# Masked attention with residual and normalisation: another order of attentions and items, and the mask row on ScalarE

**Profiler page.** How to read it: one execution, slowest core, us unless ns; L and a number is a source line. 1 busy time by engine, 2 the same in 40 slices (tenths; PEclk the granted TensorE clock), 3 DMA queues, 4 the chain that set the end, 5 groups by cost and what they waited for, 6 DMA issues and landing times.

```text
span 844.8 us, 15279 instructions
## 1 busy us (share of the span) xinstructions
PE 825.4 (98%) x5134; PEld 462.7 (55%) x5134; DVE 748.5 (89%) x1845; ACT 583.9 (69%) x975; POOL 775.5 (92%) x497
## 2 busy tenths in 40 slices
PE   8899999999999999999999999999999999999986
PEld 4344565555655555655555555555565555655543
DVE  5789888899889999899889999889998899889966
ACT  5567767667866778758786678766787667865483
POOL 3399999999999999999999999999999999999694
PEclk9999999999999999999999999999999999999999
DMA  6021130010321005000050001401023000300022
GB/s 206 14 73 40 38 101 26 26 38 14 114 65 35 26 14 174 27 13 26 13 175 26 13 26 38 150 27 38 14 75 102 1 14 14 114 25 1 1 75 74
DMA packets 40556, 44.09 MB, mean 52 GB/s; under 512 B 1953, under 2 KB 36385, under 8 KB 40481
## 3 DMA queue, kind: packets, MB, share of 16 engines
q1 hardware_dynamic: 39936, 42.87, 15.9%
q10 hardware_dynamic: 544, 0.26, 0.1%
HBM read 34.73 MB, written 8.39 MB: 51 GB/s over the span
## 4 chain that ended last, share of the span: by engine, by line
PE 88%; DVE 6%; POOL 2%; ACT 2%; issue 1%; DMA 1%; SPq 0%; DVEq 0%; POOLq 0%; ACTq 0%
PE ot_ps L418 26%; PE ps L400 19%; PE ps L465 11%; PE ps L435 9%; PE ps L406 6%; PE ps L503 6%; PE ps L477 5%; PE ps L495 3%; DVE ps L631 3%; DVE ps L616 2%; PE ps L450 1%; PE ps L441 1%; POOL psums L1001 1%; PE ps L487 1%; DMA adj_u<-in_adj_dram 1%
## 5 line engine op out<-in xcount | busy, mean ns | idle before, releaser
L1001 POOL TENSOR_TENSOR psums<-psums,probs 128x1024 f32<-128x1024 f32 x188 | 448.6, 2386 | 17.9 <-ACT probs L785 6.5
L785 ACT ACTIVATE probs<-ps 128x512 f32<-128x512 f32 x512 | 290.4, 597 | 174.5 <-DVE ps L616 167.6
L631 DVE CUSTOM_DVE_ANT_0 ps<-ps,mask_n 128x512 f32<-128x512 f32 x512 | 342.8, 712 | 58.8 <-PE ps L435 54.3
L616 DVE SCALAR_TENSOR_TENSOR ps<-mask_t,ps 128x512 f32<-128x512 uint8 x512 | 321.9, 696 | 6.1 <-PE ps L406 6.1
L418 PE MATMUL ot_ps<-probs,v_sb 128*64 128x512 f32 x1024 | 247.9, 605 | 0.0
L400 PE MATMUL ps<-staged 64*128 64x512 f32 x1536 | 221.0, 392 | 3.8 <-ACT probs L785 3.0
L400 PEld LDWEIGHTS ps<-staged 64*128 64x128 f32 x1536 | 144.9, 185 | 35.7 <-ACT probs L785 6.4
L418 PEld LDWEIGHTS ot_ps<-probs,v_sb 128*64 128x64 f32 x1024 | 62.2, 136 | 118.3 <-issue 118.2
L435 PE MATMUL ps<-staged 64*128 64x512 f32 x512 | 114.2, 444 | 3.4 <-DVE mx L631 2.2
L406 PE MATMUL ps<-mrow,sel 64*128 64x512 f32 x512 | 102.0, 392 | 0.4 <-DVE mrow L646 0.4
L986 POOL TENSOR_TENSOR staged<-plain,staged 128x512 fp32r<-128x512 f32 x64 | 81.9, 1280 | 10.4 <-ACT plain L831 9.6
(11 more groups left out here) (96 smaller groups left out, 812.6 us busy)
## 6 DMA issues: line engine op xcount, KB each, us to landing
adj_u<-in_adj_dram SPq DMA_DIRECT2D x32, 256.0 KB, 4.3
mask_t<-in_adjt_dram SPq DMA_DIRECT2D x32, 256.0 KB, 4.5
y<-in_x_dram SPq DMA_DIRECT2D x16, 512.0 KB, 4.0
xt_sb<-in_xt_dram SPq DMA_DIRECT2D x15, 512.0 KB, 3.5
out_dram<-y SPq DMA_DIRECT2D x14, 512.0 KB, 3.8
out_dram<-y SPq DMA_DIRECT2D x4, 256.0 KB, 2.3
xt_sb<-in_xt_dram SPq DMA_DIRECT2D x2, 256.0 KB, 3.4
wv<-in_wv_dram SPq DMA_DIRECT2D x1, 256.0 KB, 7.0
```

Source lines behind the costliest of these rows:

```text
L616: nc.vector.scalar_tensor_tensor(out=banks[h][:], in0=mask_t[:, j, f * HALF:(f + 1) * HALF], scalar=-1.0, in1=banks[h][:], op0=ALU.add, op ...
L631: nc.vector.tensor_tensor_reduce(out=banks[h][:], in0=banks[h][:], in1=mask_n[:, i, a * HALF:(a + 1) * HALF], scale=1.0, scalar=-3.0e38, o ...
L785: nc.scalar.activation(probs[n % RING][:, h, a], banks[h][:], ACT.Exp, scale=SCALE * BIG).then_inc(S["p_ready"], 1)
L1001: nc.gpsimd.tensor_tensor(out=psums[:, :, f], in0=psums[:, :, f], in1=both[:, :, a], op=ALU.add).then_inc(S["sum_done"], 1)
```

**Old kernel.**

- time, median of 3 runs: 846.16 us (845.04 to 846.34)
- profiled execution: its own time, its span: 846.64 us, 844.8 us
- TensorE (PE) busy: 825.4 us (98%)
- VectorE (DVE) busy: 748.5 us (89%)
- GpSimd (POOL) busy: 775.5 us (92%)
- ScalarE (ACT) busy: 583.9 us (69%)
- chain of waits, share of the span: PE 88%, DVE 6%, POOL 2%, ACT 2%
- ScalarE copy of 128x512 float32 out of PSUM: 594 ns
- ScalarE activation of 128x4: 205 ns

**Reference program.**

```python
q = split_heads(x @ Wq); k = split_heads(x @ Wk); v = split_heads(x @ Wv)
sim = einsum('bhid,bhjd->bhij', q, k) * 64 ** -0.5
sim = where(adj[:, None], sim, -finfo.max)
attn = softmax(sim, axis=-1)
out = merge_heads(einsum('bhij,bhjd->bhid', attn, v)) @ Wo + bo
x = layernorm(x + out)          # over the last axis, eps 1e-5
```

**Change tried.** The attentions of two blocks now stand together behind every even block (at block 0 those of blocks 6 and 7 of the phase before), and the items stand mostly in pairs behind the odd blocks. The last phase keeps single attentions from block 5 on. `prj_early` is projection 0 (queries, first half) of the phase after next, which now stands in block 7 of the first phase and block 5 of the second; it was projection 0 of the next phase, in block 0. The row sums and the normalisation move by a block, and the transposition of the maxima stands behind the first item (or behind the outputs). ScalarE makes the mask row with four scaled copies of 128 columns, where VectorE made it with one operation of 512. GpSimd's small operations follow the new order.

```diff
@@ -29,45 +29,58 @@
 
 
 
-
+    end = last and pp == 1
     extra = {
-        0: {0: [("prj", 0)], 1: [("prj", 1)], 2: [("prj", 2), ("split", 0)], 3: [("v", 3)], 4: [("prj", 3)], 5: [("o", 0)],
-            6: [("o", 1), ("conv", 0)], 7: [("o", 2), ("split", 1)]},
-        1: {0: [("prj", 0)], 1: [("prj", 1), ("conv", 1)], 2: [("prj", 2)], 3: [("o", 3), ("dev", 0), ("conv", 2)],
-            4: [("prj", 3), ("dev", 1)], 5: [("v", 0), ("scale", 0)], 6: [("v", 1), ("scale", 2), ("scale", 4)],
-            7: [("v", 2), ("scale", 6), ("conv", 3)]},
+        0: {1: [("prj", 1), ("prj", 2)], 2: [("split", 0)], 3: [("v", 2), ("v", 3)], 5: [("o", 0), ("prj", 3)], 6: [("conv", 0)],
+            7: [("o", 1), ("prj_early", 0), ("split", 1)]},
+        1: {0: [("conv", 1)], 1: [("prj", 1), ("prj", 2)], 2: [("dev", 0)], 3: [("o", 2), ("o", 3)], 4: [("conv", 2)],
+            5: [("prj", 3), ("prj_early", 0), ("dev", 1), ("scale", 0)], 6: [("scale", 2), ("conv", 3)],
+            7: [("v", 0), ("v", 1), ("scale", 4), ("scale", 6)]},
     }[pp]
-    after = {0: {6: [("st", 0)]}, 1: {1: [("st", 1), ("st", 2)], 2: [("agg", 0)], 4: [("st", 3), ("agg", 1)]}}[pp]
+    after = {0: {6: [("st", 0)]}, 1: {0: [("st", 1)], 1: [("agg", 0)], 4: [("st", 2), ("st", 3)], 5: [("agg", 1)]}}[pp]
     if first:
 
-        extra = {0: [("prj", 0), ("conv", 3)], 1: [("prj", 1), ("split_w", 0)], 2: [("prj", 2)], 3: [("v", 3)],
-                 4: [("prj", 3), ("split", 0)], 6: [("conv", 0)], 7: [("split", 1)]}
+        extra = {0: [("conv", 3)], 1: [("prj", 0), ("prj", 1), ("prj", 2), ("split_w", 0)], 3: [("v", 3)], 5: [("prj", 3), ("split", 0)],
+                 6: [("conv", 0)], 7: [("prj_early", 0), ("split", 1)]}
         after = {}
-    if last and pp == 1:
-
-        extra = {0: [("o", 3)], 2: [("dev", 0), ("dev", 1)], 4: [("scale", 0), ("scale", 2)], 5: [("scale", 4), ("scale", 6)]}
-        after = {1: [("st", 1), ("st", 2)], 2: [("st", 3), ("agg", 0), ("agg", 1)]}
+    if end:
+
+        extra = {1: [("o", 2), ("o", 3)], 2: [("dev", 0)], 3: [("dev", 1)], 4: [("scale", 0), ("scale", 2)], 5: [("scale", 4), ("scale", 6)]}
+        after = {0: [("st", 1)], 1: [("agg", 0)], 2: [("st", 2), ("st", 3), ("agg", 1)]}
     blocks = []
     for n in range(8):
         order = [("mt", 0), ("max", (-1, 0)), ("max", (-1, 1))] if first and n == 0 else []
-        attention = [("att", n - 1)] if n else [("att_before", 7)]
-        if last and pp == 1 and n == 7:
+        if n == 0:
+            attention = [("att_before", 6), ("att_before", 7)]
+        elif end and n > 4:
+            attention = [("att", n - 1)]
+        else:
+            attention = [("att", n - 2), ("att", n - 1)] if n % 2 == 0 else []
+        if end and n == 7:
             order += [("s", (n, 0)), ("s", (n, 1)), ("norm_own", 0)] + attention
         else:
             order += [("max", (n, 0)), ("s", (n, 0)), ("s", (n, 1)), ("max", (n, 1))]
-            if n == 0 or n == (5 if pp else 4):
+            if n % 4 == row_sums_at(end):
                 order.append(("norm", n // 4))
             order += attention
-            if n % 4 == 3:
-                order.append(("mt", n // 4 + 1))
         if n % 4 == 0:
             order.append(("raw", 0 if n else 1))
         order += after.get(n, [])
-        if n % 4 == 1:
+        if n % 4 == row_sums_at(end):
             order.append(("l", 0 if n > 4 else 1))
-        order += extra.get(n, [])
+        items = extra.get(n, [])
+        if n % 4 == 3 and not (end and n == 7):
+
+            place = max(1, len([kind for kind, _ in items if kind == "o"])) if items else 0
+            items = items[:place] + [("mt", n // 4 + 1)] + items[place:]
+        order += items
         blocks.append(order)
     return blocks
+
+
+def row_sums_at(end):
+
+    return 1 if end else 2
 
 
 ORDERS = [phase_order(0), phase_order(1)]
@@ -97,7 +110,7 @@
 UNITS = ((0, 0), (1, 0), (1, 1), (0, 1))
 
 
-BANKS_OF = {"s": 2, "max": 2, "prj": 1, "mt": 1, "v": 1, "o": 1, "l": 1, "norm": 1, "norm_own": 1}
+BANKS_OF = {"s": 2, "max": 2, "prj": 1, "prj_early": 1, "mt": 1, "v": 1, "o": 1, "l": 1, "norm": 1, "norm_own": 1}
 
 
 class BankRing:
@@ -252,9 +265,11 @@
                 n, a, h = idx
                 return S["max_red"], n_max(*max_of(s, n), a, h)
             if kind == "mt":
-                return S["mrow_done"], n_half(s, idx)
+                return S["mrow_done"], n_half(s, idx) * (T // 2)
             if kind == "prj":
                 return S["prj_out"], n_prj(s + 1, idx)
+            if kind == "prj_early":
+                return S["prj_out"], n_prj(s + 2, idx)
             if kind == "v":
                 return S["v_ready"], n_four(b + 1 if pp else b, idx)
             if kind == "l":
@@ -268,6 +283,8 @@
         def present(kind, idx, pp, first, last):
             if kind == "prj":
                 return not last or pp == 0
+            if kind == "prj_early":
+                return not last
             if kind == "mt":
                 return not (last and pp == 1 and idx == 2)
             if kind == "max":
@@ -400,7 +417,7 @@
                         nc.tensor.matmul(banks[h][:], keys[own, js], queries[own, fs], start=keys is hi[r][1] and queries is hi[r][0],
                                          stop=False)
                 if n % 4 == 0 and a == 0:
-                    pe.wait_ge(S["mrow_done"], n_half(s, f))
+                    pe.wait_ge(S["mrow_done"], n_half(s, f) * (T // 2))
                 for h in range(2):
                     own = slice(h * DH, (h + 1) * DH)
                     nc.tensor.matmul(banks[h][:], sel[own], mrow[own, f], start=False, stop=True).then_inc(S["st_full"], 1)
@@ -535,6 +552,8 @@
                             first_project(1, idx, banks[0])
                         elif kind == "prj":
                             project((s + 1) // 2, (pp + 1) % 2, idx, banks[0])
+                        elif kind == "prj_early":
+                            project(b + 1, pp, idx, banks[0])
                         elif kind == "v" and first and pp == 0:
                             first_values(idx, banks[0])
                         elif kind == "v":
@@ -639,15 +658,6 @@
                     for at in (0, DH):
                         nc.vector.tensor_reduce(m[:, at:at + T], mx[:, 4 * f:4 * f + 4], AX_X, ALU.max).then_inc(S["m_done"], 1)
 
-            def rows(s, f, bank):
-
-                dve.wait_ge(S["mt_full"], n_half(s, f))
-                rows = slice(0, DH + T)
-                nc.vector.tensor_tensor(out=mrow[rows, f % 2].rearrange("p (t q) -> p t q", q=P),
-                                        in0=bank[rows, 0:P].rearrange("p (a q) -> p a q", a=1).to_broadcast([DH + T, T // 2, P]),
-                                        in1=place[rows].to_broadcast([DH + T, T // 2, P]),
-                                        op=ALU.mult).then_inc(S["mrow_done"], 1)
-
             def normalise(s, f, bank):
 
                 if s >= 2:
@@ -704,8 +714,6 @@
                             mask(s, *idx, banks)
                         elif kind == "max":
                             maxima(*max_of(s, idx[0]), idx[1], banks)
-                        elif kind == "mt":
-                            rows(s, idx, banks[0])
                         elif kind == "norm":
                             normalise(s - 1, idx, banks[0])
                         elif kind == "norm_own":
@@ -836,6 +844,14 @@
                 if b > 0:
                     act.wait_ge(S["pv_done"], n_tile(b * 2 - 1, 4 + c))
                 nc.scalar.copy(v_sb[:, 2 * c:2 * c + 2, :], bank[:].rearrange("p (t d) -> p t d", t=2)).then_inc(S["v_ready"], 1)
+
+            def rows(s, f, bank):
+
+                act.wait_ge(S["mt_full"], n_half(s, f))
+                rows = slice(0, DH + T)
+                for t in range(T // 2):
+                    nc.scalar.activation(mrow[rows, f % 2, t * P:(t + 1) * P], bank[rows, 0:P], ACT.Copy,
+                                         scale=place[rows, t:t + 1]).then_inc(S["mrow_done"], 1)
 
             def attention(s, f):
                 act.wait_ge(S["pv_done"], n_tile(s, 4 * f + 3))
@@ -891,9 +907,12 @@
                             exp(s, *idx, banks)
                         elif kind == "raw":
                             attention(s - idx, idx)
-                        elif kind == "prj":
-                            whole_part(s + 1, idx, banks[0])
-                            rounded_part(s + 1, idx)
+                        elif kind == "mt":
+                            rows(s, idx, banks[0])
+                        elif kind in ("prj", "prj_early"):
+                            target = s + 1 if kind == "prj" else s + 2
+                            whole_part(target, idx, banks[0])
+                            rounded_part(target, idx)
                         elif kind == "v":
                             values(b + pp, idx, banks[0])
                         elif kind == "l":
@@ -922,6 +941,7 @@
```

(9 more changed lines are left out.)

**After the run.** The kernel now needs 0.61% more time.

The changed kernel takes 850.96 us (median of 6 runs, 849.87 to 852.84) against 845.79 us for the kernel before (6 runs, 845.04 to 846.6). The ratio is 1.0061, 95% interval 1.0048 to 1.0074: 5.2 us slower, where 832 us had been forecast.

A forecast was written before the change was run, and what follows sets the result against it. TensorE was taken to bound the kernel, with GpSimd capping the gain at about 3 per cent. From 846.2 us, 18 saved on changes of shape and 4 added (mask row 1, GpSimd 3) gave 832 us, range 824 to 844.

The forecast's parts named there:

- Fewer changes of shape: On TensorE: some 49 changes per batch become 38, about 0.2 us each, saving 2.2 us per batch, about 18 over eight.
- GpSimd has 3.08 us of slack in 100: Steady stretch: GpSimd has 3.08 us of slack in 100 and caps the gain at about 3 per cent.
- The cap: GpSimd's limit on the gain: its late sums hold probability buffers now and then, 3 us more.
- GpSimd's work stays the same: Steady stretch: GpSimd needs 96.9 of about 97.8 us after the change; no added work was named.
- The mask row is off the path and costs 1 us in all: Mask row: 21.8 us leaves VectorE, off the path; on ScalarE, behind the exponentials, the next scores' wait costs 1 us.
- ScalarE has room, at 72% busy: ScalarE has room for the mask row, perhaps 1.2 us each time.
- The way to the other side: TensorE waits 0.7 us at 32 mask rows and for banks every second block: about 28 us, time 856; slower 0.10.

**Why the prediction was wrong.**

The forecast was 832 us, from 18 us saved on TensorE against 1 us for the mask row and 3 us for GpSimd. The kernel takes 851.0 us, against 845.8 before. Two steps failed. ScalarE's list of work, worked off in order, was taken as room, with no term for an exponential that comes late through it; and GpSimd was taken to have 3 us of slack in 100, where it has almost none. The saving of 18 us was therefore counted in full, and none of it arrived.

**The main cause.** The steady batches gained nothing: 101.32 us each before, 101.23 after. TensorE needs less time in the new order, but waits. Once a batch TensorE stands idle for 1.15 us ahead of the transposition of the maxima, because its PSUM bank is held by a score whose exponential is late, and the exponential is late because ScalarE works its list in order: it waits for row sums that now come behind two attentions, and then has 4.6 us of other work first. The five microseconds around that transposition are where the batch loses: from the first matmul of the values ahead of it to the end of those behind it TensorE takes 4.93 us, and 3.28 us in the kernel where the wait is gone and GpSimd is relieved; the difference of 1.65 us is that of the whole batches, 101.23 against 99.56. With a conversion of 1.9 us taken out of that place (and another moved ahead of it) the wait vanished and a batch took 99.55 us. (That the late row sums are part of it is read from the timeline only; no run took them alone, nor moved the transposition back to the first place.) But the time fell by only 2.1 us, as GpSimd was the next limit: its own list of work takes 101.57 us per batch, and from the fourth batch to the seventh the batches took 101.5 us on average. With GpSimd relieved of 4.4 us per batch as well (the bias of the result left out, but for four columns), every steady batch took 99.56 us and the kernel 839.5 us, 6 us under the kernel before. With GpSimd relieved and ScalarE's list left alone it took 849.6 us. Over the steady batches the new order is thus cancelled by ScalarE's queue, and mostly would be by GpSimd if ScalarE's queue were not there.

**What the 5.2 us are.** With no gain in the middle, the edges decide: by the traces the first batch is 2.8 us longer and the last one 2.9. Two causes are seen there, and they overlap.

One is the granted clock. In the changed kernel it is 0.77 of 2.4 GHz from 25 to 40 us, 0.83 from 95 to 105 and 0.83 from 805 to 815, where the kernel before shows 0.89, 1.00 and 1.00. As TensorE runs either at 2.4 or at 1.2 GHz, that is some 14 us at the lower level against some 3. A run of the new order with the mask row on ScalarE, only with the bias left out, happened to get the clock of the kernel before. From the first mask matmul on, its first batch took 101.2 us, against 103.5 in the changed kernel and 100.4 before; its last took 113.3 us, against 114.9 and 112.0. So in the profiled executions some 3.9 us of the longer edges go with the clock, and 2.2 stay at an equal clock. Counted by the whole span (847.3 against 850.0 us) it is 2.7 us, as that run reached its first mask matmul 1.2 us later. The estimate rests on one such execution, and the bias left out may have a share in it.

The other is the mask row. Put back on VectorE in the new order, it made the kernel 847.1 us, 3.9 us less; the first batch then was 0.3 us longer than in the kernel before and the last 1.1 (113.0 against 112.0 us from the first mask matmul to the end). A part of these 3.9 us is the clock as well: the mean clock of the timed runs rose from 0.990 to 0.993, which is some 4 us less at the lower level and, as an estimate, up to 2 us of time. The same move made in the old order cost nothing (845.1 us, ratio 0.9992, interval 0.9983 to 1.0001). In the first batch of the changed kernel the row is seen at the end of a late queue:

```profile
73.04 2.04 ACT L793 ACTIVATE probs<-ps 128x512 f32<-128x512 f32 x4
74.95 0.62 ACT L839 ACTIVATE plain<-ps 128x512 f32<-128x512 f32 x1
75.60 0.62 ACT L831 CAST staged<-plain 128x512 fp32r<-128x512 f32 x1
76.12 1.12 ACT L853 ACTIVATE mrow<-ps,place 72x128 fp32r<-72x128 f32 x4
```

and the first matmul that adds the row starts 1.20 us late for it:

```profile
77.30 0.50 PE L423 MATMUL ps<-mrow,sel 64*128 64x512 f32 x2 [1.20 <-ACT mrow L853]
```

What remains was not traced part by part. With single attentions in the whole last phase the last batch took 113.8 us instead of 114.9, though the time stayed at 850.9 us, as the first batch came out 0.9 us longer in that run.

**Point by point.**

- *Fewer changes of shape, about 0.2 us each, 11 fewer in a batch, 2.2 us.* Right in kind, a little high in size. A block with one attention and one projection took 5.97 us in the kernel before, two of them 11.94; in the new order a block with two attentions takes 6.10 and one with two projections 5.46, together 11.56. That is 0.38 us for two changes, 0.19 each. The count of those that go was low: the traces have 48 changes in a steady batch before and 35 after, 13 fewer. The forecast had 49 and 38. With both limits out of the way a batch fell by 1.76 us (101.32 to 99.56), 14 us over eight batches where 18 were forecast. The Trainium skill, TensorEngine Tiling (Array Packing), Key Properties, says that going from one tiling mode to another drains TensorE; the trace agrees as far as a change has a price, 0.19 us here; a drain as such is not seen in it.
- *GpSimd has 3.08 us of slack in 100.* This step failed. The 3 us are the small gaps between some 62 instructions. The run with the conversions moved shows it: GpSimd was 96.6 to 96.8% busy there while TensorE waited for it, and it waited for others 0.4 us in 500. In the kernel before its real air was the time that it waits for another engine, which one line of the trace shows (200 to 700 us, five batches):

```profile
POOL sums L956 <- ACT rsum L809: 3.1, 5, 0.6
```

  That is 0.6 us in a batch, not 3.1. The cap had been counted as 3 us in all over the kernel. In the run with the conversions moved it took nearly the whole gain of four of the six steady batches.
- *GpSimd's work stays the same.* It became some 0.8 us longer per batch: 101.57 where the kernel before needs 100.7 (101.3 less the wait of 0.6). So in the new order GpSimd alone holds a batch above the 101.32 us of before; in the changed kernel, at 101.23 us, it only falls slowly behind, and the end comes before TensorE has to wait for it. A part of this is seen in the timeline. Four times a batch a running sum now directly follows the first sum, whose result it needs; from start to start this takes 2.54 us (once 2.86), while in the kernel before a low part stood between and started 2.32 us behind the first sum. In the changed kernel:

```profile
466.44 2.40 POOL L1018 TENSOR_TENSOR psums<-probs 128x1024 f32<-128x1024 f32 x1
468.98 4.88 POOL L1021 TENSOR_TENSOR psums<-psums,probs 128x1024 f32<-128x1024 f32 x2
```

  and before:

```profile
462.94 2.37 POOL L998 TENSOR_TENSOR psums<-probs 128x1024 f32<-128x1024 f32 x1
465.26 1.29 POOL L986 TENSOR_TENSOR staged<-plain,staged 128x512 fp32r<-128x512 f32 x1
```

- *The mask row is off the path and costs 1 us in all.* Put back on VectorE it gave 3.6 to 3.9 us, the clock's part included, and its move cost nothing in the old order. Its price on ScalarE, 1.12 to 1.14 us against 1.2 forecast, was right; the place in the queue was what mattered. In the steady batches it is small: the block with two outputs and the transposition takes 6.78 us with the row on ScalarE and 6.61 with it on VectorE, and the batch 101.23 and 101.05.
- *ScalarE has room, at 72% busy.* True as an average, and of no use: its waits for row sums and for attentions grew to 43.6 and 42.9 us over the span, from 7.0 us and nothing, and they come just ahead of the work that TensorE needs.
- *The way to the other side: mask rows and banks make TensorE wait, 28 us, 856 us.* The kind was right: a bank and the mask row. The amount was 1.15 us once a batch, and what made the kernel slower was that nothing was left to set against the edges.

**What to carry to other kernels.**

An engine that is 97% busy by the profile may be full: ask what it waits for (the list of its waits, or its start-to-start times over one period) before calling the rest slack. When work is regrouped to save time on one engine, go through the lists of the engines that work in order and look at what now stands behind a later result; a queue that waits delays all that follows, even what was ready. If a change gives less than its own price says, look for a second limit behind the first: here two small edits gave 2.1 and at most 1.3 us alone and 11.5 together. And before a few microseconds are put down to a part of the edit, compare the granted clock of the same stretches in both kernels.

**What the runs showed of the hardware.**

TensorE's granted clock fell for some microseconds behind some idle stretches of it, and not behind all of the same length. In the changed kernel TensorE waits 2.35 us up to 807.99 us, and the stretch of 8 us behind it then shows a clock of 0.79 of the full 2.4 GHz, which is part of it at 1.2 GHz. The block there took 7.33 us from its first mask matmul to the next block's. In the run with only GpSimd relieved TensorE waits the same 2.35 us up to 806.91 us, the clock stays at 1.00 and the block takes 5.73 us. The timed runs of the changed kernel fall into spans of 848.0 to 848.3 us with a mean clock of 0.992 to 0.993 and 850.0 to 851.0 us with 0.988 to 0.989. So a wait of 2 us at an edge can cost 1.6 us more, by chance. In the first batch it is alike: in the new order TensorE waits 1.33 and then 0.80 us near 100 us, in all six kernels that have it, and five of them show a clock of 0.83 from 95 to 105 us and the sixth 1.00; the two kernels with the old order have neither wait there and show 1.00. The Trainium skill, TensorE: Matmul & The Clock Gate, Why this matters for your kernels, warns of idle gaps between bursts of matmuls, since the clock goes back to its lower level; these traces agree in part, as the same gap of 2.35 us did it in one run and not in another.
